# Two or four heads in one score product: the narrow key steps of the second attention

## The chip, the cores and the metric

One Trainium2 chip; the kernel runs on 8 of its cores, each with a quarter of the tokens of one of the two batch items in the second half of the layer. The metric is device time in microseconds (us) of the slowest core, and of several executions the median.

## The reference

A transformer layer: modulated layer norm, a causal attention of 16 heads of 16, a second modulated norm, a second causal attention of 16 heads of 64 with a low-rank key and value, and a mixture of experts. The part that the change touches, cut:

```python
kv = (kv_latent @ Wkvb).reshape(b, t, H, NOPE).transpose(0, 2, 1, 3)
q = concatenate([q_nope, rope(q_rope)]); k = concatenate([kv, rope(k_rope)])
att = einsum('bhqd,bhkd->bhqk', q, k) / sqrt(D)          # H = 16, D = 64, t = 2048
att = softmax(where(tril(ones((t, t))), att, -inf), axis=-1)
y = einsum('bhqk,bhkd->bhqd', att, v) ; y = y.transpose(0, 2, 1, 3).reshape(b, t, H * D)
return y @ Wo
```

## The kernel before

Five stages follow one another on each core: `project1`, `attention1`, `project2`, `attention2` and `experts`. Only `attention2` is changed. A core owns 512 queries (`OWN`): of every 128 tokens, 32 (`STEP`). With Wkvb folded into the queries, all heads share the same keys.

`attention2` works through 4 groups of 4 heads. Its steps, and what the trace shows of them:

- R, row maxima: for each head and each 128 of its queries a product against 512 keys (TensorE, line 1432), whose maximum VectorE takes (1385, 1387 with the causal mask). 40 a group. In the groups after the first, the ninth is preceded by 24 products that only keep TensorE occupied (1431).
- M: the 16 x 128 maxima are turned (1436), negated by VectorE (1397), and stored by two DMAs of SP (1303) into a row of the queries (`q_shift`), so that the score product subtracts them. The first scores of a group wait for these stores.
- S, scores: key tiles of 128 keys from the last (kt = 15) to the first (kt = 0). Under causality the step kt concerns the 512 - 32 kt queries from `first_query(kt)` on. A step is two items (j = 0, 1) of two heads: for each head a mask product of 32 columns (1455), a product of the high halves with queries (1459) and one of the low halves (1460, `key_lo[r]`, different for heads of either parity), all into one bank of the four of `pS`. ScalarE takes the exponential of each head's bank into `prob` (1361). `prob` is a ring of 6 steps.
- V, values: one product a head (1472, arrays of 32 columns), once all four exponentials of the step are there.
- Sums: GpSimd adds `prob` into `zsum` for kt of 3 and more (1339). Z: TensorE adds up over keys with ones (1492, 1495), VectorE takes the reciprocal (1406) and multiplies (1409). A step's exponentials wait until values and sums of the step six before have been taken.
- A: at the end, products with Wo (58 to 60).

The order on TensorE is one list, written ahead of time: `order()` asks `Estimate`, a model of costs, which of the ready steps (maxima, scores, values, sums) to issue next. All engines walk the same list, so an instruction that waits holds back all that stand behind it on its engine. The maxima of the next group may enter the list once the group at work is 4 steps old (in group 0: from the start). SP loads the queries of the group after next (1290, six DMAs of 256 KB) once the last scores of a group are in, at that place of the list; the stores of M stand in the same queue.

The semaphores `s_psum` and `exp_ready` count banks of scores written and exponentials taken; before, both count 4 a step, which gives waits like this one (line 1471 and after):

```python
pe.wait_ge(exp_ready, HG * n + HG)
for h in range(HG):
    mm = pe.matmul(pO[32 * h:32 * h + 32, at:OWN], m.lat[:, kt, :], prob[:, n % RING, h, at:OWN], ...)
```

Of the kernel before, what the change touches and what calls it, by code (L numbers as in the profile page):

```python
# [25 lines left out]
P = 128  # L26
# [1066 lines left out]
def attention2(nc, d, m):  # L1093
# [6 lines left out]
    with ExitStack() as ctx:  # L1100
# [36 lines left out]

        FILLS, NEG_STORES, QUERY_LOADS = 8, 16 * 2, 16 * 6
# [6 lines left out]
        class Estimate:  # L1145
# [13 lines left out]
            def ready(self, item):  # L1159
                step, g = item[:2]  # L1160
                at = self.pe
                if step == "S":
                    at = max(at, self.s_free[self.s_used % NS], self.s_free[(self.s_used + 1) % NS] - 0.05)
                    if item[2:] == (KTILES - 1, 0):
                        at = max(at, self.shift[g])
                elif step == "V":
                    at = max(at, self.exp[item[1:]])
                    if item[2] == KTILES - 1:
                        at = max(at, self.copied)
                else:  # L1170
                    at = max(at, self.r_free[self.r_used % NR])
                    if step == "M":
                        at = max(at, self.full)
                    if step == "Z":
                        at = max(at, self.added[g, HELD], self.exp[g, 0])
                return at + self.SWITCH * (self.mode != self.MODES[step])

            def issue(self, item):
# [11 lines left out]
                if step == "S":  # L1190
                    kt, j = item[2:]
                    n = OWN - first_query(kt)
                    self.pe = at + 4 * (max(self.CYCLE * n, 0.06) + 0.02) + 0.05
# [4 lines left out]
                    for r in range(2):  # L1198
                        self.act += 0.1 + n / 1200
                        self.s_free[self.s_used % NS] = self.exp[g, kt] = self.act + self.HANDOVER  # L1200
                        self.s_used += 1
                    if j == J - 1 and (g, kt) in pool_add:
# [37 lines left out]
        def order():  # L1240
            scores = [("S", *step, j) for step in every_step for j in range(J)]
# [4 lines left out]
            while scores or values or side or sums:  # L1246
# [4 lines left out]
                if side and (side[0][0] in "MW" or side[0][1] <= max(0, steps_in - 8) // (J * KTILES) + 1):  # L1251
# [16 lines left out]
                steps_in += item[0] == "S"  # L1268
# [13 lines left out]
        bank_use = {x: n for n, x in enumerate(uses)}  # L1282

# [9 lines left out]
        def _(sp):  # L1293
# [3 lines left out]
            for item in program:  # L1297
# [7 lines left out]
                if step == "S" and item[2:] == (0, J - 1) and g + 2 < NG:  # L1305
                    sp.wait_ge(s_psum, HG * KTILES * (g + 1))
# [4 lines left out]
        def _(pool):  # L1311
# [10 lines left out]
            for n, (g, kt) in enumerate(pool_steps):  # L1322
# [15 lines left out]
                pool.wait_ge(exp_ready, HG * step_no[g, kt] + HG)  # L1338
# [3 lines left out]
        def _(act):  # L1342
            for item in program:
                step, g = item[:2]
                if step == "S":
# [13 lines left out]
                    for h in (2 * j, 2 * j + 1):  # L1359
                        act.wait_ge(s_psum, HG * n + h + 1)  # L1360
                        act.activation(prob[:, n % RING, h, at:OWN], pS[:, (HG * n + h) % NS, at:OWN], ACT.Exp, scale=SCALE).then_inc(exp_ready, 1)  # L1361
# [53 lines left out]
        def _(pe):  # L1415
            for item in program:
# [27 lines left out]
                if step == "S":  # L1444
                    _, _, kt, j = item
                    n, at = HG * step_no[g, kt] + 2 * j, first_query(kt)
# [5 lines left out]
                    for r in range(2):  # L1452
                        if n + r >= NS:
                            pe.wait_ge(exp_ready, n + r - NS + 1)
                        pe.matmul(pS[:, (n + r) % NS, at:at + STEP], m.own_after[:, :], m.eye_half[:, 0, 0:STEP],
                                  start=True, stop=False, skip_group_check=True)
                    for r in range(2):
                        h, bank = slot(2 * j + r), (n + r) % NS
                        pe.matmul(pS[:, bank, at:OWN], key_hi[:, keys], q_both[:, g % 2, h, at:OWN], start=False, stop=False, skip_group_check=True)  # L1459
                        pe.matmul(pS[:, bank, at:OWN], key_lo[r][:, keys], q_shift[:, g % 2, h, at:OWN],  # L1460
                                  start=False, stop=True, skip_group_check=True).then_inc(s_psum, 1)
                if step == "V":
# [7 lines left out]
                    pe.wait_ge(exp_ready, HG * n + HG)  # L1470
# [15 lines left out]
                if step == "Z":  # L1486
                    pe.wait_ge(exp_ready, HG * KTILES * (g + 1))
# [429 lines left out]
```

## Time and profile before

| | us |
|---|---|
| median of 3 runs (lowest, highest) | 969.3 (963.64, 971.47) |
| profiled execution | 970.87 |
| its span (slowest core, core 7) | 969.1 |
| spans of the eight cores | 955.0 to 969.1 |
| second attention on core 7, from the span's start | 650 to 893 |

Busy shares of the span on core 7: TensorE 85%, its weight loads 48%, VectorE 69%, ScalarE 48%, GpSimd 26%. In the profile PE is TensorE, PEld its weight load, DVE VectorE, ACT ScalarE, POOL GpSimd, SP the engine that issues DMAs. Times in a timeline are microseconds from the span's start. The ends of products are modelled and products overlap, so what one costs is read from the start of one to the start of the next. The granted clock is 1.00 at 2.4 GHz and 0.5 at 1.2 GHz; a value between is a mean over the stretch.

### The profile page before, as it was taken

The numbers are of one execution on the slowest core, as the hardware profiler recorded it, in microseconds if no ns is written. First come the engines' busy times: TensorE is split into PE (matmuls) and PEld (weight loads), VectorE is DVE, ScalarE is ACT, GpSimd is POOL, SyncE is SP. The second block draws the span as 40 slices with busy tenths as digits, with TensorE's granted clock in tenths as the row PEclk, the third lists the DMA queues.
The fourth block names the chain that finished last, engine by engine and source line by source line (L and its number), as shares of the span: only waits on it lengthen the run. The fifth ranks groups of instructions, "written<-read, shape, count | busy, mean of one in ns | idle before, by whom it ended". The sixth has DMA issues, their size and how long they took to land. (4 is left out here: it accounts for less than half of the span.)

```text
span 969.1 us, 14854 instructions; the slowest of 8 cores (955.0 to 969.1 us)
## 1 busy us (share of the span) xinstructions
PE 823.9 (85%) x5604; PEld 461.8 (48%) x5604; DVE 670.1 (69%) x1395; ACT 462.0 (48%) x1011; POOL 249.6 (26%) x178
## 2 busy tenths in 40 slices
PE   4785738989999999999999876868999989998497
PEld 2573313343443434443443225643766647575376
DVE  5985828788988889978885738569464727602656
ACT  2230224646677676777667763110255425464141
POOL 4454000000010001000000214342384919373200
PEclk8885657779999999999999997889699979979598
DMA  6485980000270009102000002246002030000000
GB/s 206 153 244 126 183 101 1 1 2 2 41 93 1 1 2 117 17 2 54 28 1 2 1 1 87 69 150 158 14 2 67 1 66 2 1 2 1 1 0 23
DMA packets 31367, 48.95 MB, mean 51 GB/s; under 512 B 5664, under 2 KB 18112, under 8 KB 29888
## 3 DMA queue, kind: packets, MB, share of 16 engines
q1 hardware_dynamic: 31296, 48.01, 22.6%
q8 instruction: 44, 0.72, 0.3%
q14 instruction: 27, 0.22, 0.1%
HBM read 31.48 MB, written 13.11 MB: 46 GB/s over the span
## 5 line engine op out<-in xcount | busy, mean ns | idle before, releaser
L742 ACT ACTIVATE a_prob<-a_pS 128x512 f32<-128x512 f32 (+3 forms) x640 | 299.9, 535 | 192.2 <-PE a_pS L834 114.2
L763 DVE TENSOR_REDUCE a_rowmax<-a_pR 128x2 f32<-128x1024 f32 x192 | 229.8, 1222 | 57.9 <-PE a_pR L815 56.2
L834 PE MATMUL a_pS<-a_q,a_key 64*128 64x512 f32 (+3 forms) x640 | 192.1, 447 | 33.8 <-DMA a_q<-a_neg 18.1
L834 PEld LDWEIGHTS a_pS<-a_q,a_key 64*128 64x128 f32 x640 | 91.9, 195 | 168.1 <-ACT a_prob L742 141.4
L856 PE MATMUL a_pO<-a_prob,a_val 128*32 128x512 f32 (+3 forms) x1280 | 157.9, 570 | 0.9 <-ACT a_prob L742 0.9
L1361 ACT ACTIVATE a_prob<-a_pS 128x32 f32<-128x32 f32 (+15 forms) x256 | 89.9, 396 | 126.6 <-PE a_pS L1460 121.1
L815 PE MATMUL a_pR<-a_key,a_q 64*128 64x512 f32 (+3 forms) x640 | 141.5, 457 | 9.9 <-DVE a_rowmax L763 5.7
L1339 POOL TENSOR_TENSOR a_zsum<-a_zsum,a_prob 128x128 f32<-128x128 f32 (+12 forms) x52 | 109.6, 2108 | 96.7 <-ACT a_prob L1361 95.1
L767 DVE CUSTOM_DVE_ANT_0 a_pR<-a_pR,causal 128x128 f32<-128x128 f32 (+3 forms) x256 | 119.8, 513 | 21.1 <-PE a_pR L815 20.9
L718 POOL TENSOR_TENSOR a_out<-a_out,mod 128x256 f32<-128x256 f32 x16 | 11.7, 731 | 429.7 <-DVE a_out L789 429.7
L815 PEld LDWEIGHTS a_pR<-a_key,a_q 64*128 64x128 f32 x640 | 68.1, 205 | 64.9 <-DVE a_rowmax L763 30.1
L1459 PE MATMUL a_pS<-q_both,key_hi 128*128 128x32 f32 (+15 forms) x256 | 90.8, 364 | 0.0
L1460 PE MATMUL a_pS<-q_shift,key_lo 128*128 128x32 f32 (+15 forms) x256 | 82.7, 333 | 0.0
L1385 DVE TENSOR_REDUCE a_rowmax<-a_pR 128x1 f32<-128x512 f32 x96 | 61.9, 685 | 23.5 <-PE a_pR L1432 22.4
L1432 PE MATMUL a_pR<-key_hi,q_both 128*128 128x512 f32 x160 | 67.6, 465 | 0.0
L1406 DVE RECIPROCAL a_pR<-a_pR 128x512 f32<-128x512 f32 x4 | 13.5, 3366 | 77.4 <-PE a_pR L1495 77.4
L1460 PEld LDWEIGHTS a_pS<-q_shift,key_lo 128*128 128x128 f32 x256 | 55.0, 215 | 0.7
L1459 PEld LDWEIGHTS a_pS<-q_both,key_hi 128*128 128x128 f32 x256 | 53.7, 210 | 0.7
L1387 DVE CUSTOM_DVE_ANT_0 a_pR<-a_pR,own_causal 128x512 f32<-128x512 f32 x64 | 43.7, 704 | 10.2 <-PE a_pR L1432 9.4
L856 PEld LDWEIGHTS a_pO<-a_prob,a_val 128*32 128x32 f32 x1280 | 26.1, 110 | 36.0 <-ACT a_prob L742 25.7
L841 PE MATMUL a_pS<-eye_half,after_half 64*128 64x64 bf16 x512 | 43.1, 198 | 0.0
L1472 PE MATMUL a_pO<-a_prob,lat 128*32 128x32 f32 (+15 forms) x512 | 41.4, 415 | 0.0
(241 smaller groups left out, 1080.9 us busy)
## 6 DMA issues: line engine op xcount, KB each, us to landing
a_key<-mid_qk SPq DMA_DIRECT2D x18, 256.0 KB, 11.5
a_q<-mid_qk SPq DMA_DIRECT2D x18, 256.0 KB, 11.6
mid_qk<-p_qk_hi SPq DMA_DIRECT2D x16, 256.0 KB, 3.7
mid_qk<-p_qk_lo SPq DMA_DIRECT2D x16, 256.0 KB, 5.0
p_x<-in_x_dram SPq DMA_DIRECT2D x4, 512.0 KB, 8.9
mid_u<-p_x SPq DMA_DIRECT2D x4, 512.0 KB, 4.6
p_x<-mid_u SPq DMA_DIRECT2D x4, 512.0 KB, 11.6
q_both<-mid_q SPq DMA_DIRECT2D x8, 256.0 KB, 5.2
```

Source lines behind the costliest of these rows:

```text
L742: act.activation(prob[:, n % 4, h, at:GT], pS[:, (HG * n + h) % NS, at:GT], ACT.Exp).then_inc(exp_ready, 1)
L763: dve.tensor_reduce(rowmax[:, c % 2, :, j, t, kc], pR[:, bank, :, 0:n], axis=AX.X, op=ALU.max).then_inc(r_read, 1)
L767: last = dve.tensor_tensor_reduce(out=pR[:, bank, half, 0:n], in0=pR[:, bank, half, 0:n], in1=m.causal[:, GT - n:GT], scale=1.0, scalar=-3 ...
L815: mm = pe.matmul(pR[:, bank, half, 0:n], q[g % 2][half][rows64, j, at:at + P], key[g % 2][rows64, j, GT * kc:GT * kc + n], start=True, sto ...
L834: mm = pe.matmul(pS[:, (n + r) % NS, at:GT], key[g % 2][rows64, j, P * kt:P * kt + P], q[g % 2][r][rows64, j, c * GT + at:(c + 1) * GT], s ...
L856: mm = pe.matmul(pO[32 * h:32 * h + 32, at:GT], val[g % 2][:, kt, h, :], prob[:, n % 4, h, at:GT], start=(kt == 0), stop=kt == 4 * c + 3)
L1339: pool.tensor_tensor(zsum[:, g % 2, :, at:OWN], zsum[:, g % 2, :, at:OWN], prob[:, slot, :, at:OWN], ALU.add).then_inc(z_added, 1)
L1361: act.activation(prob[:, n % RING, h, at:OWN], pS[:, (HG * n + h) % NS, at:OWN], ACT.Exp, scale=SCALE).then_inc(exp_ready, 1)
L1385: dve.tensor_reduce(result, pR[:, bank, :], axis=AX.X, op=ALU.max).then_inc(r_read, 1)
L1432: pe.matmul(pR[:, bank, :], q_both[:, g % 2, slot(h), P * t:P * t + P], key_hi[:, GT * kc:GT * kc + GT], start=True, stop=True).then_inc(r ...
L1459: pe.matmul(pS[:, bank, at:OWN], key_hi[:, keys], q_both[:, g % 2, h, at:OWN], start=False, stop=False, skip_group_check=True)
L1460: pe.matmul(pS[:, bank, at:OWN], key_lo[r][:, keys], q_shift[:, g % 2, h, at:OWN], start=False, stop=True, skip_group_check=True).then_inc ...
```

## The change

In the steps with kt of 12 and more (128 queries or fewer) the four heads of a group share one bank: one mask product over 4 x 32 columns, one high product over four times the queries, two low products (one for each parity) over twice the queries, and one exponential. In kt 8 to 11 (160 to 256 queries) two heads of the same parity share a bank: one mask, one high and one low product over both, one exponential, and two such items a step. In kt 0 to 7 each head keeps its own bank; the four products of an item are as before. Scores now begin at column 0 of a bank. The waits count banks (`banks_upto`) instead of four a step, and `Estimate` prices the new items, so that the order may differ.

```diff
+        def slots_by_bank(kt):
+            if OWN - first_query(kt) <= P:
+                return [[(0, 1, 2, 3)]]
+            if OWN - first_query(kt) <= 2 * P:
+                return [[(0, 1)], [(2, 3)]]
+            return [[(0,), (2,)], [(1,), (3,)]]
...
                 if step == "S":
-                    at = max(at, self.s_free[self.s_used % NS], self.s_free[(self.s_used + 1) % NS] - 0.05)
+                    for n, _ in enumerate(slots_by_bank(item[2])[item[3]]):
+                        at = max(at, self.s_free[(self.s_used + n) % NS] - 0.05 * n)
...
-                    self.pe = at + 4 * (max(self.CYCLE * n, 0.06) + 0.02) + 0.05
+                    item_banks = slots_by_bank(kt)[j]
+                    products = 3 if len(item_banks[0]) == HG else 2 * len(item_banks)
+                    self.pe = at + products * (max(self.CYCLE * n * len(item_banks[0]), 0.15) + 0.02) + 0.06
...
-                    for r in range(2):
-                        self.act += 0.1 + n / 1200
+                    for slots in item_banks:
+                        self.act += 0.1 + n * len(slots) / 1200
...
-            scores = [("S", *step, j) for step in every_step for j in range(J)]
+            scores = [("S", *step, j) for step in every_step for j in range(len(slots_by_bank(step[1])))]
...
-                if side and (side[0][0] in "MW" or side[0][1] <= max(0, steps_in - 8) // (J * KTILES) + 1):
+                if side and (side[0][0] in "MW" or side[0][1] <= max(0, steps_in - 4) // KTILES + 1):
...
-                steps_in += item[0] == "S"
+                steps_in += item[0] == "S" and last_item(item)
...
+        bank_slots = lambda bank, count, n: pS[:, bank % NS, 0:count * n].rearrange("p (h n) -> p h n", h=count)
...
-                if step == "S" and item[2:] == (0, J - 1) and g + 2 < NG:
-                    sp.wait_ge(s_psum, HG * KTILES * (g + 1))
+                if step == "S" and item[2] == 0 and last_item(item) and g + 2 < NG:
+                    sp.wait_ge(s_psum, banks_upto[g, 0])
                     load_group(sp, g + 2)
...
-                pool.wait_ge(exp_ready, HG * step_no[g, kt] + HG)
+                pool.wait_ge(exp_ready, banks_upto[g, kt])
...
-                    for h in (2 * j, 2 * j + 1):
-                        act.wait_ge(s_psum, HG * n + h + 1)
-                        act.activation(prob[:, n % RING, h, at:OWN], pS[:, (HG * n + h) % NS, at:OWN], ACT.Exp, scale=SCALE).then_inc(exp_ready, 1)
+                    by_slot = prob[:, n % RING].rearrange("p (j r) n -> p r j n", r=2)
+                    for bank, slots in enumerate(slots_by_bank(kt)[j], first_bank[item]):
+                        act.wait_ge(s_psum, bank + 1)
+                        both, columns = slots[-1] // J - slots[0] // J + 1, slice(slots[0] % J, slots[-1] % J + 1)
+                        result = by_slot[:, slots[0] // J:slots[-1] // J + 1, columns, at:OWN]
+                        scores = bank_slots(bank, len(slots), OWN - at).rearrange("p (r j) n -> p r j n", r=both)
+                        act.activation(result, scores, ACT.Exp, scale=SCALE).then_inc(exp_ready, 1)
...
-                    for r in range(2):
-                        if n + r >= NS:
-                            pe.wait_ge(exp_ready, n + r - NS + 1)
-                        pe.matmul(pS[:, (n + r) % NS, at:at + STEP], m.own_after[:, :], m.eye_half[:, 0, 0:STEP],
+                    for bank, slots in enumerate(item_banks, first_bank[item]):
+                        if bank >= NS:
+                            pe.wait_ge(exp_ready, bank - NS + 1)
+                        corner = bank_slots(bank, len(slots), OWN - at)[:, :, 0:STEP]
+                        pe.matmul(corner, m.own_after[:, :], m.eye_half[:, 0, 0:STEP].unsqueeze(1).broadcast_to([P, len(slots), STEP]),
                                   start=True, stop=False, skip_group_check=True)
-                    for r in range(2):
-                        h, bank = slot(2 * j + r), (n + r) % NS
-                        pe.matmul(pS[:, bank, at:OWN], key_hi[:, keys], q_both[:, g % 2, h, at:OWN], start=False, stop=False, skip_group_check=True)
-                        pe.matmul(pS[:, bank, at:OWN], key_lo[r][:, keys], q_shift[:, g % 2, h, at:OWN],
-                                  start=False, stop=True, skip_group_check=True).then_inc(s_psum, 1)
+                    for bank, slots in enumerate(item_banks, first_bank[item]):
+                        result = bank_slots(bank, len(slots), OWN - at)
+                        pe.matmul(result, key_hi[:, keys], q_both[:, g % 2, slots[0]:slots[-1] + 1, at:OWN], start=False, stop=False, skip_group_check=True)
+                        for r in sorted({slot // J for slot in slots}):
+                            mine = [slot for slot in slots if slot // J == r]
+                            place = slice(slots.index(mine[0]), slots.index(mine[-1]) + 1)
+                            mm = pe.matmul(result[:, place], key_lo[r][:, keys], q_shift[:, g % 2, mine[0]:mine[-1] + 1, at:OWN],
+                                           start=False, stop=True, skip_group_check=True)
+                        mm.then_inc(s_psum, 1)
```

## Rows read from the trace of the kernel before

**Rows 1.** The page's first line: the span

```profile
span 969.1 us, 14854 instructions; the slowest of 8 cores (955.0 to 969.1 us)
```

**Rows 2.** Busy time by stage: us from start, engines' busy us, PEclk (granted clock), DMA

```profile
650.00:893.00 243.00, 231.43 (x1732) 149.68 (x1732) 126.71 (x244) 94.85 (x265) 133.02 (x68) 0.90 0.13 31
```

**Rows 3.** The same view inside the second attention, cut by groups of heads

```profile
681.00:694.00 13.00, 12.91 (x64) 10.44 (x65) 2.21 (x5) 2.70 (x12) 2.17 (x3) 0.51 0.01 1
694.00:728.00 34.00, 34.00 (x278) 23.33 (x277) 22.16 (x44) 19.60 (x52) 26.76 (x11) 1.00 0.01 2
728.00:741.00 13.00, 13.00 (x142) 7.02 (x134) 1.85 (x1) 4.30 (x18) 2.46 (x4) 1.00 0.52 123
741.00:781.00 40.00, 40.00 (x311) 27.57 (x309) 29.74 (x60) 19.89 (x50) 32.84 (x13) 1.00 0.08 17
781.00:800.00 19.00, 15.19 (x115) 8.97 (x113) 2.78 (x3) 4.70 (x18) 2.17 (x3) 0.73 0.25 51
840.00:862.00 22.00, 22.00 (x186) 16.55 (x179) 4.05 (x2) 10.38 (x35) 9.76 (x8) 0.69 0.00 1
```

**Rows 4.** Timeline of TensorE, score products: start us, duration us, line, output, inputs, shape

```profile
701.91 0.22 PE L1455 MATMUL a_pS<-eye_half,own_after 128*128 128x32 bf16 x2
...
702.54 0.39 PE L1432 MATMUL a_pR<-key_hi,q_both 128*128 128x512 f32 x1
...
706.86 0.21 PE L1455 MATMUL a_pS<-eye_half,own_after 128*128 128x32 bf16 x2
706.92 0.39 PE L1459 MATMUL a_pS<-q_both,key_hi 128*128 128x320 f32 x1
707.15 0.31 PE L1460 MATMUL a_pS<-q_shift,key_lo 128*128 128x320 f32 x1
707.29 0.31 PE L1459 MATMUL a_pS<-q_both,key_hi 128*128 128x320 f32 x1
...
725.43 0.47 PE L1459 MATMUL a_pS<-q_both,key_hi 128*128 128x512 f32 x1
725.75 0.39 PE L1460 MATMUL a_pS<-q_shift,key_lo 128*128 128x512 f32 x1
725.98 0.40 PE L1459 MATMUL a_pS<-q_both,key_hi 128*128 128x512 f32 x1
...
728.34 0.21 PE L1455 MATMUL a_pS<-eye_half,own_after 128*128 128x32 bf16 x2
...
728.86 0.21 PE L1455 MATMUL a_pS<-eye_half,own_after 128*128 128x32 bf16 x2
...
787.66 0.24 PE L1455 MATMUL a_pS<-eye_half,own_after 128*128 128x32 bf16 x2
```

**Rows 5.** Waits, narrow steps of groups 0 and 1: us in total, times, longest

```profile
PEld a_pS L1455 <- ACT a_prob L1361: 1.4, 6, 0.3
...
PEld a_pS L1455 <- ACT a_prob L1361: 1.3, 2, 0.7
```

**Rows 6.** Instructions by form, second attention: exponentials; count, busy us, mean ns, idle before

```profile
L1361 ACT ACTIVATE a_prob<-a_pS 128x512 f32<-128x512 f32 x16 | 8.5, 596 | 6.3 <-PE a_pS L1460 6.3
...
L1361 ACT ACTIVATE a_prob<-a_pS 128x128 f32<-128x128 f32 x16 | 4.0, 277 | 13.6 <-PE a_pS L1460 13.4
```

**Rows 7.** Instructions by form, second projection: products of four pieces and of one

```profile
L58 PE MATMUL p_pR<-p_xT_hi,p_wq_lo 128*128 128x512 f32 x32 | 13.8, 430 | 3.4 <-DVE p_xT_lo L1020 3.0 <-DVE p_early L1037 0.5
...
L58 PE MATMUL p_pR<-p_xT_hi,p_wk_lo 128*128 128x512 f32 x16 | 6.9, 430 | 1.8 <-DVE p_early L1037 1.8
```

**Rows 8.** Timeline around the ends of groups 0 and 1, all engines

```profile
720.79 0.27 PE L1436 MATMUL a_pR<-eye,a_fullmax 128*16 128x128 f32 x1
...
727.71 0.69 SPq L1290 DMA_DIRECT2D q_shift<-mid_q  x1
...
780.58 1.40 SPq L1303 DMA_DIRECT2D q_shift<-a_neg  x2
...
786.73 0.24 PE L1455 MATMUL a_pS<-eye_half,own_after 128*128 128x32 bf16 x2 [3.81 <-DMA q_shift<-a_neg]
```

More of the change, by code:

```diff
@@ L1136, in attention2 @@
         SPLIT_AT = KTILES // 2
+        def slots_by_bank(kt):
[4 more added lines that the diff above has]
+            return [[(0,), (2,)], [(1,), (3,)]]
+        first_bank, banks_upto, banks = {}, {}, 0
+        for number, kt in every_step:
+            for j, item_banks in enumerate(slots_by_bank(kt)):
+                first_bank["S", number, kt, j] = banks
+                banks += len(item_banks)
+            banks_upto[number, kt] = banks
+        last_item = lambda item: item[3] == len(slots_by_bank(item[2])) - 1
         FILLS, NEG_STORES, QUERY_LOADS = 8, 16 * 2, 16 * 6
@@ L1197, in issue @@
                     self.act = max(self.act, free, self.pe + self.LATENCY)
-                    for r in range(2):
-                        self.act += 0.1 + n / 1200
+                    for slots in item_banks:
+                        self.act += 0.1 + n * len(slots) / 1200
                         self.s_free[self.s_used % NS] = self.exp[g, kt] = self.act + self.HANDOVER
                         self.s_used += 1
-                    if j == J - 1 and (g, kt) in pool_add:
+                    if last_item(item) and (g, kt) in pool_add:
                         self.pool = max(self.pool, self.act + self.HANDOVER) + 0.2 + n / 116
@@ L1445, in _ @@
                     _, _, kt, j = item
-                    n, at = HG * step_no[g, kt] + 2 * j, first_query(kt)
+                    at, item_banks = first_query(kt), slots_by_bank(kt)[j]
                     if kt == KTILES - 1 and j == 0:
@@ L1469, in _ @@
                         pe.matmul(pO[:, :], none[:, 0:P], none[:, :], start=True, stop=False, skip_group_check=True)
-                    pe.wait_ge(exp_ready, HG * n + HG)
+                    pe.wait_ge(exp_ready, banks_upto[g, kt])
                     for h in range(HG):
@@ L1486, in _ @@
                 if step == "Z":
-                    pe.wait_ge(exp_ready, HG * KTILES * (g + 1))
+                    pe.wait_ge(exp_ready, banks_upto[g, 0])
                     pe.wait_ge(z_added, pool_add[g, HELD] + 1)
```

## The prediction, made before the changed kernel was run

> **What bounds the kernel now.** I read the page first: the slowest core spans 969.1 us [rows 1], and its profiled execution took 970.87 us; the difference of 1.8 us lies outside the span and is not touched. Then I cut the span into stages. The second attention runs from 650 to 893 us: TensorE is busy 231.43 of 243 us, ScalarE 94.85, VectorE 126.71, GpSimd 133.02 [rows 2]. Everything behind it needs its output, so what it saves moves the end. A busy TensorE need not be a full one, so I cut the stage further, by its four groups of heads [rows 3]. The score steps of group 0 begin at 681, of group 1 at 728, of group 2 at 787, of group 3 soon after 840. Between 694 and 781 TensorE has no gap at all, while VectorE is busy 29.74 of 40 us and GpSimd 32.84 of 40. The granted clock is 1.00 (2.4 GHz) in most of it, but 0.51 in 681 to 694, and a mean of 0.73 in 781 to 800 and of 0.69 in 840 to 862. Worked out with levels 1 and one half, that is 12.7 us, 19 x 0.27 x 2 = 10.3 us and 22 x 0.31 x 2 = 13.6 us at 1.2 GHz. The reader is to see an engine that works through a list in order, and whose list contains many short products.
>
> How short products cost is in the timeline of single products [rows 4]. An item (two heads: two masks, four products) with 32 queries takes 0.52 us from its first mask to the next mask (728.34 to 728.86), one with 256 queries 0.63 (701.91 to 702.54). Eight times the columns cost a fifth more: below 256 columns a product costs about 0.11 us whatever its width. The six widths between, read the same way, give 0.51, 0.53, 0.55, 0.56, 0.57 and 0.58. Above 256 it follows the columns: 0.14 with 320 (707.15 to 707.29), 0.23 with 512 (725.75 to 725.98). The masks take 0.06 (706.86 to 706.92). The first product behind a mask takes 0.09 more than the others (0.23 with 320, 0.32 with 512), which I read as a wait for its weights.
>
> **The change, part by part.** Steps are named by key tile kt, with n = 512 - 32 kt queries.
>
> Four heads together (kt 15 to 12, n = 32 to 128). A step was two items; it becomes one mask of 128 columns, one product of 4n columns and two of 2n. With first products of 0.15, 0.20, 0.26 and 0.32 (128 and 256 columns are placed between 0.11 and 0.23, 384 between 0.23 and 0.32) and 0.11 or 0.12 for each of the other two, the steps cost 0.06 + 0.15 + 0.22 = 0.43, then 0.48, 0.54 and 0.61, against 1.04, 1.02, 1.06 and 1.10 before. That saves 0.61 + 0.54 + 0.52 + 0.49 = 2.16 us. The wider mask streams 96 columns more, 0.04 us each at 2.4 GHz: 2.0 us a group remain.
>
> Two heads together (kt 11 to 8, n = 160 to 256). An item becomes one mask and two products of 2n columns: 0.06 + 0.23 + 0.14 = 0.43 for kt 11, then 0.49, 0.55 and 0.61 (384 and 448 columns between 320 and 512), against 0.56, 0.57, 0.58 and 0.63. That is 0.26 for one item of each step, 0.52 for both, and 0.45 a group with the wider masks. Few products go here that were not already paid by the column.
>
> So 2.45 us a group, 9.8 us in four groups at 2.4 GHz. Steps with over 256 queries keep their products.
>
> The same at 1.2 GHz. The item with 32 queries takes 0.93 there (786.73 to 787.66 [rows 4, 8]). In groups 0 and 2 the first three steps run at that clock, in group 3 kt 12 to 8 do. There the saving doubles: 1.55 + 1.55 + 0.9 = 4.0 us more, if the clock rises as much earlier as the work does. If it rises at the same time of day, other work takes the freed slow time and the extra is 0. I take 2.0, and keep 0 and 4.0 for the range.
>
> Banks. An item took two of four score banks, so a step used all four, and TensorE waited for exponentials: 1.4 us in the narrow steps of group 0, 1.3 in those of group 1 [rows 5]. Now four narrow steps fit in the four banks. The waits of the two groups together bound the gain: 0 to 2.7, and I take 1.3, since the products behind (values) wait for the same exponentials.
>
> Exponentials. Four of 128 columns at 0.277 us become one of 512 at 0.596 [rows 6], and fewer instructions are issued. ScalarE is busy 40% of the stage, so this is worth nothing by itself; its cover is the wait for scores, which stays. Its scattered write could cost 0.5 us more before the wide one passed the four (4 x 0.277 = 1.11).
>
> The planner (the Estimate that writes the order) prices kt 15 to 13 at 0.57 to 0.60 instead of 0.74 and kt 7 and 6 a little dearer (0.74 an item for 0.61 and 0.66). Row maxima still enter after four steps. I cost the new order at 0, because the narrow steps lie ahead of the maxima and the dearer ones offset them. What it could cost is in the rivals.
>
> Sum: 9.8 + 2.0 + 1.3 = 13.1 us, between 9.8 and 9.8 + 4.0 + 2.7 = 16.5. From 970.9 that is 957.8 for the profiled execution. The median before is 1.6 us lower (969.3), so the forecast is 969.3 - 13.1 = 956.2, with 953 to 960 as the likeliest case's own range. About 1% is what a measurement of this kernel can tell from no change.
>
> **Wide patterns, a rule against the change.** A wide product reads its queries in separate pieces, one a head. Products of 512 columns that read four pieces of 128 (wq_lo, 0.430 us) and one piece (wk_lo, 0.430) cost the same in this trace [rows 7], so I cost the pieces at nothing. The wide mask also writes in pieces of 32 columns; no row shows that. The Trainium skill, PSUM — Partial Sum Buffer, Specifications, says that any non-contiguous access pattern in PSUM slows products significantly. By that rule the 48 wide masks would be slow, and the time would be that of the rival on patterns below.
>
> **Rivals.**
> The row maxima set the pace. The maxima of the next group, VectorE's work, must all end before that group's scores may start. If they and not TensorE's list set a group's length, then in groups 0 to 2 the 0.45 of the pairs and the bank waits bring nothing (2.7 us), and in group 0, whose maxima run from its start, its narrow steps neither (2.8): 7.6 to 10.4 left, about 960. Against it: VectorE idles a quarter of 741 to 781 [rows 3]. GpSimd's sums, 32.84 of 40 there, would bind only if that stretch shrank by 7 us.
>
> The stores come behind the loads. In group 1 the last scores came before the maxima were turned, so SP issued the next queries first; the stores of the maxima went out at 780.58 and TensorE stood until 786.73 (3.81 us of idle), and the clock was low afterwards [rows 3, 8]. In group 0 the maxima were turned at 720.79 and the loads came at 727.71, three steps later. If faster steps put the loads first there too, 3.8 us and half of 10.2 us at the low clock are lost: 956.2 + 8.9 = 965. Against it: a margin of 6.9 us.
>
> The clock stays up. The first steps of group 1 ran at 1.00, those of group 3 fell into a low stretch of 13.6 us [rows 3]. If it stayed up in group 3 as it did in group 1, half of that less the part already counted (0.5) comes back: about 950. For it: the same steps at the start of group 1 kept 1.00. Against: the values and sums that stand ahead of group 3's scores stay as they are.
>
> The clock stays down: slower. If TensorE, done sooner with the narrow scores, is left with gaps at the start of each group, and the clock is low through all of 728 to 741, 781 to 800 and 840 to 862, that is 13 + 8.7 + 8.4 = 30.1 us more at half speed and 15.1 us lost: 971. It decides from 26 us of additional low time. Against it: those stretches are dense, with values and sums waiting in the list.
>
> The patterns cost: the change doesn't do what it says. If each of the 48 wide masks takes 0.23 us, as a product of 512 columns, instead of 0.06, 8.2 us are given back: 964.
>
> **How the numbers follow.** Forecast 0.47; maxima 0.18; loads first 0.10; clock up 0.13; clock down 0.06; patterns 0.06. Faster by over 1% (below 959.6) is 0.42 of the forecast, 0.06 of the maxima, 0.01 of the loads and all of the clock up: 0.62. Slower by over 1% would need more than clock down's own sum: 0.05 with what I have not thought of. The rest, 0.33, is within 1%. The range 948 to 965 leaves out the clock down and the tails of the others.
>
> **What would show it.** In the profile after: 224 products fewer, masks included (128 from the steps of four heads, 96 from those of two), and 80 exponentials fewer; a step of kt 15 in about 0.45 us at the full clock; steps of kt 8 unchanged at 1.2; groups 0 to 3 each shorter by 2.5 to 4 us. A start of group 1 behind a wait on DMA would show the loads first; wide masks far over 0.1 us the patterns; a granted clock below 0.85 in the stage (0.90 now [rows 2]) the clock down. The forecast is wrong if the narrow steps shrink as said and the starts of the next groups do not move.

## The result and the profile after

The changed kernel is faster: the ratio of its time to that before is 0.9721 with a 95% interval of 0.9667 to 0.9775, about 942 us for 969. Forecast were 956.2, with a range of 948 to 965: the sign came, the size did not. (Three of the five executions of the changed kernel, 968 to 999 us long at a lower clock on some cores, are left out, as are such executions of the kernel before.) A second comparison, with six executions of the changed kernel for two, gave 0.9782 (0.9721 to 0.9842); the two overlap and leave a gain of 21 to 27 us.

The page of the changed kernel opens with the span, which stands for [rows 1], and with TensorE's busy time and instructions:

```profile
span 940.3 us, 14326 instructions; the slowest of 8 cores (935.4 to 940.3 us)
## 1 busy us (share of the span) xinstructions
PE 789.7 (84%) x5380; PEld 428.6 (46%) x5380; DVE 669.0 (71%) x1395; ACT 451.4 (48%) x931; POOL 249.6 (27%) x178
```

Busy time by stage and by group of heads, core 6, in the columns of [rows 2]. The first row is the second attention, the others answer to [rows 3]: the starts of groups 0, 1, 2 and 3, with the body of group 0 as the second of them:

```profile
645.00:867.00 222.00, 208.31 (x1509) 124.08 (x1509) 126.74 (x245) 85.39 (x187) 133.00 (x68) 0.95 0.14 34
669.00:682.00 13.00, 10.61 (x37) 6.83 (x38) 8.34 (x22) 1.75 (x4) 2.70 (x4) 0.61 0.45 113
682.00:716.00 34.00, 34.00 (x261) 22.28 (x258) 21.84 (x44) 17.96 (x40) 26.20 (x11) 1.00 0.01 1
716.00:729.00 13.00, 13.00 (x123) 6.17 (x116) 3.69 (x2) 4.32 (x11) 4.35 (x5) 1.00 0.52 123
768.00:787.00 19.00, 14.68 (x110) 8.09 (x109) 6.29 (x9) 6.37 (x14) 7.09 (x7) 0.82 0.13 27
825.00:847.00 22.00, 22.00 (x198) 14.85 (x195) 4.05 (x2) 15.75 (x38) 19.86 (x12) 1.00 0.00 1
```

The stage takes 222 us where it took 243, at a granted clock of 0.95 where it was 0.90. The start of group 3 runs at 1.00; in [rows 3] it had 0.69. Group 2 still starts with TensorE idle and with a clock below 1.

The steps themselves, from the timeline (a step of kt 15 at 1.2 GHz, an item of kt 11, then kt 15 and 14 of group 1 at 2.4 GHz, and the queue of SP around the start of group 2):

```profile
675.44 0.27 PE L1480 MATMUL a_pS<-eye_half,own_after 128*128 128x128 bf16 x1 [0.56 <-DMA q_shift<-a_neg]
...
676.11 0.77 PE L1456 MATMUL a_pR<-key_hi,q_both 128*128 128x512 f32 x1
...
684.30 0.20 PE L1480 MATMUL a_pS<-eye_half,own_after 128*128 128x64 bf16 x1
...
684.72 0.20 PE L1480 MATMUL a_pS<-eye_half,own_after 128*128 128x64 bf16 x1
...
716.27 0.23 PE L1480 MATMUL a_pS<-eye_half,own_after 128*128 128x128 bf16 x1
716.31 0.31 PE L1484 MATMUL a_pS<-q_both,key_hi 128*128 128x128 f32 x1
716.46 0.36 PE L1488 MATMUL a_pS<-q_shift,key_lo 128*128 128x64 f32 x2
716.74 0.85 PE L1501 MATMUL a_pO<-a_prob,lat 128*32 128x384 f32 x8
717.53 0.23 PE L1480 MATMUL a_pS<-eye_half,own_after 128*128 128x128 bf16 x1
...
718.03 0.91 PE L1501 MATMUL a_pO<-a_prob,lat 128*32 128x416 f32 x8
...
764.43 1.26 SPq L1310 DMA_DIRECT2D q_both<-mid_q  x2
765.74 1.82 SPq L1323 DMA_DIRECT2D q_shift<-a_neg  x2
...
772.33 0.29 PE L1480 MATMUL a_pS<-eye_half,own_after 128*128 128x128 bf16 x1 [4.32 <-DMA q_shift<-a_neg]
```

Kt 15 takes 0.47 us (716.27 to 716.74; forecast 0.43) and 0.67 at 1.2 GHz, where two items took 1.86 [rows 4, 8]. Kt 14 takes 0.50 (forecast 0.48), an item of kt 11 takes 0.42 (0.43). A wide mask is followed by its product after 0.04 us (716.27 to 716.31), where the two narrow masks of an item took 0.06 together [rows 4]. The wait ahead of group 2 is still there, 4.32 us for 3.81 [rows 8]: SP's loads stand ahead of the stores, and the first mask follows 6.6 us behind the issue of these.

To compare stages rather than whole executions, each core's trace was cut at the first score mask of each group. Medians of the eight cores: group 0 took 46.2 us before and 40.7 after, group 1 58.2 and 55.9, group 2 56.8 and 53.0, group 3 (to the copy of its output) 39.3 and 30.2. What lies behind hardly moves (84.6 and 85.0). **Stage time** below is the time from a core's first product of row maxima to its last instruction: 315.1 before, 294.5 after. **Low time** is the sum of the stretches at 1.2 GHz in a core's clock records that touch the time between the first score and the last copy of outputs, each counted whole: 34.1 and 17.1. Half of it bounds what the lower clock costs, as a product at 1.2 GHz takes at most twice its time at 2.4 (the step of kt 15 0.67 us for 0.47). It comes near where TensorE is busy (before, cores 3 and 5 lack the 13.7 us of group 3, and their stage is 6 us shorter than that of cores 1 and 2), and is too much where TensorE waits in part of a stretch, as ahead of groups 0 and 2.

The stage thus gained 20.6 us in the median, and 23.8 from the slowest core before to the slowest after (318.4 and 294.6). The rest of the first comparison lies ahead of it: the slowest core began its row maxima at 650.7 us before and at 645.7 after, with the same code in front; the medians are 648.0 and 642.6. The profile of the kernel before points to a source. On all eight cores it has 85 to 102 us, in the first 210, at a granted clock of 0.81, neither of the two levels; neither profile of the changed kernel has any. Core 7 before and core 6 after:

```profile
45.00:79.00 34.00, 28.35 (x148) 24.36 (x146) 27.20 (x51) 10.55 (x18) 12.92 (x9) 0.81 0.82 249
0.00:212.00 212.00, 149.68 (x820) 85.26 (x820) 152.39 (x316) 66.44 (x135) 53.81 (x41) 0.73 0.49 116
```

```profile
0.00:212.00 212.00, 143.97 (x830) 81.42 (x830) 155.16 (x329) 68.02 (x138) 53.83 (x41) 0.80 0.50 116
```

In the other profiles, too, this start differs from core to core and from one execution to the next, between 639 and 666 us. It is not the change's.

### The profile page after: what moved, and what is told of

Its sections match the earlier page's. It is cut to its first block and busy times, and to the rows that moved or that the text cites. A ratio compares the mean times of both kernels' runs of the same rounds, so it can differ in the third digit from the quotient of the medians.

```text
span 940.3 us, 14326 instructions; the slowest of 8 cores (935.4 to 940.3 us)
## 1 busy us (share of the span) xinstructions
PE 789.7 (84%) x5380; PEld 428.6 (46%) x5380; DVE 669.0 (71%) x1395; ACT 451.4 (48%) x931; POOL 249.6 (27%) x178
## 5 line engine op out<-in xcount | busy, mean ns | idle before, releaser
L834 PE MATMUL a_pS<-a_q,a_key 64*128 64x512 f32 (+3 forms) x640 | 188.3, 441 | 35.5 <-DMA a_q<-a_neg 19.7
L834 PEld LDWEIGHTS a_pS<-a_q,a_key 64*128 64x128 f32 x640 | 89.9, 191 | 166.1 <-ACT a_prob L742 137.9
L856 PE MATMUL a_pO<-a_prob,a_val 128*32 128x512 f32 (+3 forms) x1280 | 154.4, 558 | 1.1 <-ACT a_prob L742 1.1
L1385 ACT ACTIVATE a_prob<-a_pS 128x384 f32<-128x384 f32 (+9 forms) x176 | 78.8, 499 | 114.1 <-PE a_pS L1488 110.7
L1484 PE MATMUL a_pS<-q_both,key_hi 128*128 128x384 f32 (+9 forms) x176 | 70.7, 404 | 0.0
L1488 PE MATMUL a_pS<-q_shift,key_lo 128*128 128x320 f32 (+9 forms) x192 | 62.1, 341 | 0.0
L1501 PE MATMUL a_pO<-a_prob,lat 128*32 128x32 f32 (+15 forms) x512 | 40.6, 409 | 0.0
L1488 PEld LDWEIGHTS a_pS<-q_shift,key_lo 128*128 128x128 f32 x192 | 37.6, 200 | 0.9
L767 DVE DVE_READ_ACCUMULATOR2_ANT a_rowmax<- 128x1 f32 x256 | 36.5, 143 | 0.0
```

The source lines that it names most:

```text
L767: last = dve.tensor_tensor_reduce(out=pR[:, bank, half, 0:n], in0=pR[:, bank, half, 0:n], in1=m.causal[:, GT - n:GT], scale=1.0, scalar=-3 ...
L834: mm = pe.matmul(pS[:, (n + r) % NS, at:GT], key[g % 2][rows64, j, P * kt:P * kt + P], q[g % 2][r][rows64, j, c * GT + at:(c + 1) * GT], s ...
L856: mm = pe.matmul(pO[32 * h:32 * h + 32, at:GT], val[g % 2][:, kt, h, :], prob[:, n % 4, h, at:GT], start=(kt == 0), stop=kt == 4 * c + 3)
L1385: act.activation(result, scores, ACT.Exp, scale=SCALE).then_inc(exp_ready, 1)
L1484: pe.matmul(result, key_hi[:, keys], q_both[:, g % 2, slots[0]:slots[-1] + 1, at:OWN], start=False, stop=False, skip_group_check=True)
L1488: mm = pe.matmul(result[:, place], key_lo[r][:, keys], q_shift[:, g % 2, mine[0]:mine[-1] + 1, at:OWN], start=False, stop=True, skip_group ...
```

## The experiments

All figures are medians of the eight cores of one profiled execution, in us. (In "products apart", "kept busy" and "stores first in the kernel before" one core had 75 us at 1.2 GHz ahead of the stage and began it some 20 us late; the stage times leave that out.)

| kernel | group 0 | 1 | 2 | 3 | stage time | low time |
|---|---|---|---|---|---|---|
| before | 46.2 | 58.2 | 56.8 | 39.3 | 315.1 | 34.1 |
| changed | 40.7 | 55.9 | 53.0 | 30.2 | 294.5 | 17.1 |
| changed, again | 40.7 | 55.9 | 53.0 | 30.2 | 294.5 | 17.1 |
| order only | 47.0 | 58.3 | 58.3 | 39.1 | 317.4 | 39.3 |
| products apart | 46.4 | 57.6 | 56.2 | 37.1 | 311.0 | 34.1 |
| pairs only | 44.8 | 57.6 | 57.2 | 35.5 | 308.4 | 29.0 |
| fours only | 41.6 | 49.4 | 48.9 | 36.9 | 290.7 | 10.2 |
| group 3 apart | 40.6 | 55.4 | 53.2 | 39.1 | 301.8 | 29.0 |
| before, more products in group 3 | 46.9 | 58.1 | 57.9 | 36.6 | 314.2 | 25.6 |
| before, stores first | 46.5 | 54.5 | 53.5 | 39.3 | 308.3 | 27.3 |
| changed, stores first | 40.6 | 51.7 | 50.5 | 30.2 | 287.6 | 8.5 |
| the same, masks apart | 41.3 | 52.1 | 51.0 | 30.7 | 290.5 | 10.2 |
| the same, exponentials apart | 40.6 | 51.7 | 50.5 | 30.2 | 287.9 | 10.2 |
| the same, kept busy | 37.8 | 51.7 | 50.5 | 30.2 | 285.1 | 0.0 |

**The changed kernel again**, with no edit.

> The changed kernel once more, beside new runs of the kernel before. In the first pair of profiles the second attention starts 5 us earlier after the change, although nothing ahead of it was changed. If that is a difference of the executions, the kernel before now starts it as early, and the gain is 17 to 22 us; if the change really brings it, the gain is 25 to 29 us again. In the profile of the changed kernel no low clock is expected at the start of group 3, and the wait of group 2 for the stores of the row maxima stays at 4 us.

Measured: ratio 0.9782 (0.9721 to 0.9842), and the same stage to a tenth, with no low clock in group 3 and the wait at group 2 still there (4.2 us in the median). Its spans go from 934.3 to 940.6 us, as in the first profile; the new comparison puts the gain at 21 us, near that of the stage.

**Only the steps of four heads.**

```diff
             if OWN - first_query(kt) <= P:
                 return [[(0, 1, 2, 3)]]
-            if OWN - first_query(kt) <= 2 * P:
-                return [[(0, 1)], [(2, 3)]]
             return [[(0,), (2,)], [(1,), (3,)]]
```

> Only the steps with up to 128 queries (kt 15 to 12) keep the merged heads; kt 11 to 8 are as before. By the theory that shorter lists of products bring the gain in their own size: 2.0 of 2.45 us a group at 2.4 GHz are kept, so within 2 to 4 us of the full change. By the rival that the dense start of group 3 needs both (its steps kt 12 to 8 ran at 1.2 GHz before): the low stretch of group 3 is back, 13 us at half speed, and the time is 6 to 10 us over the full change.

Measured: ratio 0.9733 (0.9669 to 0.9797), not told apart from the full change; stage time 290.7, 3.8 us less than with the pairs. Neither theory had that. The low stretch of group 3 stays away without the pairs. And with other prices the planner turns group 2's maxima earlier against the scores, so the stores go out ahead of the loads: the wait at group 2 and its low stretch are gone, and that is worth more than the pairs. Against "stores first" below, which has the pairs and no such wait, this kernel's stage is 3.1 us longer. (Some of the later work moves from groups 1 and 2 into group 3 in this order.)

**Only the steps of two heads.**

```diff
-            if OWN - first_query(kt) <= P:
-                return [[(0, 1, 2, 3)]]
-            if OWN - first_query(kt) <= 2 * P:
+            if P < OWN - first_query(kt) <= 2 * P:
                 return [[(0, 1)], [(2, 3)]]
```

> Only kt 11 to 8 are merged, by two heads; kt 15 to 12 are as before. By the theory of sizes: 0.45 us a group and up to 0.9 where the clock is low, 2 to 3 us less than the kernel before. By the rival (what follows the narrowest steps decides the clock of group 3): the low stretch of group 3 is gone with the pairs alone, and the time is 8 to 12 us below the kernel before.

Measured: ratio 0.9918 (0.9867 to 0.9969), 8 us; stage time 6.7 less. In group 3 a low stretch of 6.8 us is left on all eight cores. So the size is nearer to the rival's, but the pairs only halve the stretch; the narrowest steps matter too.

**Only the new order**: products, banks and exponentials as before, put out in the order that the changed planner writes.

```diff
+        priced = slots_by_bank
+        slots_by_bank = lambda kt: [[(0,), (2,)], [(1,), (3,)]]
...
-        program = order()
+        program = [x for item in order() for x in
+                   ([(*item[:3], j) for j in range(J)] if item[0] == "S" and len(priced(item[2])) == 1 else [item])]
```

> The products, masks, banks and exponentials of the kernel before, in the order that the changed planner writes. By the theory that fewer products bring the gain: within 3 us of the kernel before, and the low stretch at the start of group 3 stays. By the rival that the new order brings a good part of it: 5 to 12 us faster, with no low stretch in group 3.

Measured: ratio 1.0017 (0.9972 to 1.0063), stage time 317.4, and a low stretch of 10 to 17 us in group 3 on all eight cores. The order brings nothing by itself.

**Products apart**: masks, banks, exponentials and order of the changed kernel, but two products a head.

```diff
-                        pe.matmul(result, key_hi[:, keys], q_both[:, g % 2, slots[0]:slots[-1] + 1, at:OWN], start=False, stop=False, skip_group_check=True)
...
+                        for place, mine in enumerate(slots):
+                            pe.matmul(result[:, place], key_hi[:, keys], q_both[:, g % 2, mine, at:OWN], start=False, stop=False, skip_group_check=True)
+                            mm = pe.matmul(result[:, place], key_lo[mine // J][:, keys], q_shift[:, g % 2, mine, at:OWN],
+                                           start=False, stop=True, skip_group_check=True)
```

> The changed kernel with its masks, banks, exponentials and order, but with two products for each head again, each into its own part of the shared bank. By the theory that the products bring the gain: most of it is lost, group 3 has its low stretch again, and the time is 12 to 20 us over the changed kernel. By the rival that shared banks and exponentials bring a good part: 4 to 10 us over it.

Measured: stage time 311.0, 16.5 us over the changed kernel, and low stretches in group 3 again, of 10 to 14 us, on five of eight cores; ratio to before 0.9968 (0.9920 to 1.0015). The products carry the gain. Masks, banks and exponentials together bring the 6.4 us between this kernel and the order alone, 2.6 of it low time.

**Group 3 apart**: the merged steps in groups 0 to 2 only.

```diff
-            if OWN - first_query(kt) <= P:
+            if g < NG - 1 and OWN - first_query(kt) <= P:
                 return [[(0, 1, 2, 3)]]
-            if OWN - first_query(kt) <= 2 * P:
+            if g < NG - 1 and OWN - first_query(kt) <= 2 * P:
                 return [[(0, 1)], [(2, 3)]]
```

> The heads are merged in groups 0 to 2 only; group 3 is as in the kernel before. By the theory that group 3's narrow products themselves come before its low clock: the stretch of 13 to 17 us at 1.2 GHz after its start is back, and group 3 takes 8 to 9 us more than in the changed kernel. By the rival that the clock depends on what came before (groups 0 to 2, their waits): no low stretch, and group 3 takes 3 us more.

Busy time of the 40 us ahead of the fall of the clock in group 3 and of the 20 behind it, core 0:

```profile
786.00:826.00 40.00, 40.00 (x325) 25.11 (x323) 27.23 (x51) 16.59 (x44) 22.31 (x11) 1.00 0.01 1
826.00:846.00 20.00, 20.00 (x152) 16.31 (x151) 0.45 (x1) 12.56 (x36) 15.48 (x9) 0.66 0.00 1
```

Measured: group 3 takes 39.1, 8.9 more than in the changed kernel, and the low stretch is back on all eight cores (0.66 to 0.76 in this window); ratio to before 0.9833 (0.9745 to 0.9920). What came ahead of group 3 is as in the changed kernel (on core 0 the same 1174 products in the same order from the first row maxima on), so the low clock does not come without group 3's own narrow products, and the rows show TensorE busy throughout, ahead of the fall and behind it. On the other cores, too, no gap of over 0.03 us stands in the 40 us ahead of the fall.

**More products in group 3** of the kernel before: zeros that the next mask discards.

```diff
+                        if g == NG - 1 and kt >= 12:
+                            pe.matmul(pS[:, (n + r) % NS, :], none[:, 0:P], none[:, :], start=True, stop=False, skip_group_check=True)
                         pe.matmul(pS[:, (n + r) % NS, at:at + STEP], m.own_after[:, :], m.eye_half[:, 0, 0:STEP],
```

> The kernel before with 16 products more: in group 3, ahead of each mask of kt 15 to 12, one product of 512 columns of zeros into the bank that the mask begins anew (0.21 us each, 3.4 us together). By the theory that the clock fell there because a run of short products left TensorE with few columns: the low stretch of group 3 is gone, half of 13.7 us comes back, and the kernel is 2 to 4 us faster than before although its list is longer. By the rival that only the length of the list counts: 3 to 4 us slower, and the low stretch stays.

The same 20 us of group 3, core 1, and three rows of its timeline:

```profile
838.00:858.00 20.00, 20.00 (x209) 14.41 (x204) 4.06 (x2) 10.49 (x41) 11.12 (x8) 1.00 0.01 2
```

```profile
841.39 0.39 PE L1456 MATMUL a_pS<-a_none 128*128 128x512 bf16 x1
841.62 0.18 PE L1457 MATMUL a_pS<-eye_half,own_after 128*128 128x32 bf16 x1
841.64 0.38 PE L1456 MATMUL a_pS<-a_none 128*128 128x512 bf16 x1
```

Measured: group 3 at 1.00 on all eight cores and 36.6 us long, 2.7 less than before although 16 products were added; stage time 314.2, the ratio 0.9959 (0.9915 to 1.0003) not told from 1. The length of the list does not set that clock; what stands in it does. On the two cores of the profile before that had no low stretch (3 and 5) group 3 took 33.4: 16 products of 0.21 to 0.23 us make that 36.8 to 37.1, close to this kernel's 36.6.

**Stores first**: SP issues the loads for the group after the next only behind the stores of the next group's maxima.

```diff
-                if step == "S" and item[2] == 0 and last_item(item) and g + 2 < NG:
-                    sp.wait_ge(s_psum, banks_upto[g, 0])
-                    load_group(sp, g + 2)
+                scored = scored | {g} if step == "S" and item[2] == 0 and last_item(item) else scored
+                stored = stored | {g} if step == "M" else stored
+                for done in sorted(scored):
+                    if done + 1 in stored and done + 2 < NG:
+                        scored = scored - {done}
+                        sp.wait_ge(s_psum, banks_upto[done, 0])
+                        load_group(sp, done + 2)
```

> The changed kernel with one order turned on SP's queue: the queries of the group after the next are loaded only after the stores of the next group's maxima. By the theory that these loads hold group 2 back: the wait of 4.3 us at its first mask is gone, its 6.8 us at 1.2 GHz with it, and from the first row maxima of the stage to the end it takes 286 to 289 us instead of 294.2. By the rival that the stores land late for another reason, or that the work only piles up elsewhere: 292 to 294.

The start of group 2, SP's queue and TensorE's first mask, and the busy times of its first 19 us, core 2:

```profile
770.28 1.40 SPq L1324 DMA_DIRECT2D q_shift<-a_neg  x2
771.72 0.64 SPq L1310 DMA_DIRECT2D q_shift<-mid_q  x1
...
773.29 0.23 PE L1485 MATMUL a_pS<-eye_half,own_after 128*128 128x128 bf16 x1
```

```profile
773.00:792.00 19.00, 18.84 (x167) 11.92 (x165) 9.77 (x17) 8.88 (x20) 13.41 (x9) 1.00 0.36 84
```

Measured: no wait at group 2, clock 1.00 behind it, stage time 287.6, 6.9 us under the changed kernel; ratio 0.9692 (0.9613 to 0.9770). Group 1 is 4.2 us shorter and group 2 2.5.

**Stores first in the kernel before**, the same edit there.

```diff
-                if step == "S" and item[2:] == (0, J - 1) and g + 2 < NG:
-                    sp.wait_ge(s_psum, HG * KTILES * (g + 1))
-                    load_group(sp, g + 2)
...
+                    if done + 1 in stored and done + 2 < NG:
+                        scored = scored - {done}
+                        sp.wait_ge(s_psum, HG * KTILES * (done + 1))
+                        load_group(sp, done + 2)
```

> The kernel before with the stores of the next group's maxima ahead of the loads on SP's queue, and nothing of the change. By the theory that the wait at group 2's start and the low clock behind it belong to SP's order and not to the products: the wait of 3.8 us and the 6.8 to 10.2 us at 1.2 GHz behind it are gone, 7 to 9 us less from the first row maxima to the end (306 to 308 instead of 315), and the low stretch of group 3 stays, since its narrow products stay. By the rival that in the longer list the narrow products of group 2 alone bring the low clock: only the wait goes, 311 to 312.

Measured: stage time 308.3, 6.8 less, and no low stretch in group 2 on seven of eight cores; that of group 3 stays on six. The wait and the clock behind it belong to SP's order and not to the change. The whole time did not follow: ratio 1.0057 (1.0004 to 1.0110). In the profiled execution core 5 began its row maxima at 666.0 us, the other seven by 648.2. It had run 75 us of the stage ahead at 1.2 GHz, and the slowest core sets the time. One core in each of two other kernels shows the same stretch; whether this kernel tends to it more, these runs don't settle.

**Masks apart**, on the kernel with the stores first.

```diff
-                        corner = bank_slots(bank, len(slots), OWN - at)[:, :, 0:STEP]
-                        pe.matmul(corner, m.own_after[:, :], m.eye_half[:, 0, 0:STEP].unsqueeze(1).broadcast_to([P, len(slots), STEP]),
-                                  start=True, stop=False, skip_group_check=True)
+                        for place in range(len(slots)):
+                            pe.matmul(bank_slots(bank, len(slots), OWN - at)[:, place, 0:STEP], m.own_after[:, :], m.eye_half[:, 0, 0:STEP],
+                                      start=place == 0, stop=False, skip_group_check=True)
```

> The kernel with the stores first, each wide mask again as masks of 32 columns, one a head: 80 products more. By the theory that a wide mask costs about as much as a narrow one, whatever its pieces: 80 x 0.06 = 4.8 us more than with wide masks, 292 us from the first row maxima to the end. By the rival that the pieces of a wide mask are dear (0.23 us each): 48 x 0.23 = 11.0 go and 128 x 0.06 = 7.7 come, 3 us less, 284.

Measured: 290.5, 2.9 us more; ratio to before 0.9793 (0.9713 to 0.9873). Groups 0 to 3 together take 2.1 us more for 80 masks more, 0.026 each; the rest lies outside them. That is less than the 0.06 of the theory, which is what two narrow masks take together [rows 4]. The wide masks save what the narrow ones cost; their pieces cost nothing that shows.

**Exponentials apart**, on the same kernel: one a head again.

```diff
-                        act.activation(result, scores, ACT.Exp, scale=SCALE).then_inc(exp_ready, 1)
+                        for place, mine in enumerate(slots):
+                            done = act.activation(by_slot[:, mine // J, mine % J, at:OWN], scores[:, place], ACT.Exp, scale=SCALE)
+                        done.then_inc(exp_ready, 1)
```

> The kernel with the stores first, one exponential for each head again: 80 more on ScalarE. By the theory that the exponentials are covered by the list of products: within 1 us of the shared ones, 287 from the first row maxima to the end. By the rival that the narrow steps now wait for exponentials (four of 32 to 128 columns take 0.8 to 1.1 us, a step of products 0.4 to 0.7): 2 to 4 us more, shown as waits of score products and of values for ScalarE.

Measured: 287.9, within 0.3 us, and groups 1 to 3 the same to a tenth. The narrow exponentials are covered.

**Kept busy**, on the same kernel: products that nobody reads where TensorE waits ahead of group 0; the first line stands in R (`ahead` is the program up to the first score), the second ahead of M's wait.

```diff
+                    keep_busy(item in ahead)
...
+                    keep_busy(10 * (g == 0))
...
+            def keep_busy(count):
+                for _ in range(count):
+                    pe.matmul(pS[:, NS - 1, 0:2 * P], m.eye_half[:, 0, :], m.eye_half[:, :, :], start=True, stop=True)
```

> The kernel with the stores first, and products that nobody reads (256 columns, 0.11 us each) where TensorE waits ahead of group 0: one ahead of each product of row maxima up to the first score, ten ahead of the turning of the maxima. By the theory that the waits there come before the 6.8 to 10.2 us at 1.2 GHz at group 0's start: that stretch is gone, half of it comes back, and from the first row maxima to the end it takes 282 to 284 us instead of 287. By the rival that the low clock there has another cause, or that the added products delay the maxima: 287 to 290.

Busy times around group 0's start on core 1, of the kernel with the stores first and of this one:

```profile
671.00:686.00 15.00, 12.71 (x60) 8.96 (x60) 7.63 (x20) 2.26 (x6) 3.45 (x4) 0.66 0.26 68
```

```profile
671.00:686.00 15.00, 15.00 (x116) 10.74 (x115) 10.79 (x23) 7.03 (x16) 11.05 (x8) 1.00 0.01 2
```

Measured: low time 0 on seven of eight cores, group 0 shorter by 2.8 us, stage time 285.1. The sign is the theory's and the size a little less (2.5 us for 8.5 of low time, in part of which TensorE had waited); the way to group 0's first score grew by 0.9. Ratio to before 0.9683 (0.9629 to 0.9737). Of the versions tried this has the shortest stage, 9.4 us under the changed kernel. The gain in the whole time over it is not resolved by these intervals.

## Why the prediction missed

**The sizes of the products were right.** 224 products and 80 exponentials fewer came exactly (5604 to 5380, 1011 to 931), the steps within 0.01 to 0.04 us. With half of the low time taken off each core, the stage went from 297.9 to 286.0 in the median: an estimate of 11.9 us at 2.4 GHz, where 9.8 and 1.3 for the banks had been forecast. Where neither wait nor low clock disturbs, a group saves 2.8 (group 1, stores first in both kernels), 3.0 (group 2, likewise) and 3.2 (group 3, against cores 3 and 5): 2.45 and a third of a microsecond to three quarters for what the banks and the masks bring. In group 1 the waits of mask weights for exponentials did not go (1.5 us after, 1.3 before [rows 5]); in group 0 they did, but for 0.2 of 1.4.

**The step that failed is the clock's**: the term "extra at 1.2 GHz", taken at 2.0 and bounded by 4.0. Measured are 17.0 us of low time less, so up to 8.5 us in the median, and up to 12.0 on the slowest cores (41.0 to 17.1). Two errors lie in it. First, it counted only the narrow steps' own saving at the lower clock, as though a stretch could do no more than shrink with its work. In group 3 the stretch vanished, on all eight cores. That was the rival "the clock stays up", and its price for group 3, 6.3 beside the 2.9 of the forecast (2.45 and half of 0.9), 9.2 together, is what group 3 lost (9.1). But it had a chance of 0.13. Second, the ground given against it was wrong: the values and sums ahead of group 3 are the same in "group 3 apart", where the low clock is back. The clock falls only where group 3 has its narrow score products, and merging them or putting wide products of zeros between them takes the fall away. They are needed for it, but not enough: the same ones kept 1.00 on some cores (two before, three in "products apart"). Two readings should have weighed more: the same steps of group 1 kept 1.00 in [rows 3], and in the profile before, cores 3 and 5 show 1.00 from 843 to 863 us where the other six show 0.62 to 0.75. The prediction read core 7 alone. What in those products the chip answers to, their number, width or weight loads, and what decides between cores with the same list, the runs don't separate.

**Groups 0 and 2** lost 5.5 and 3.8 us for the 3.9 and 3.2 forecast: low stretches of 13.7 to 17.1 and 6.8 to 10.2 us became 6.8 to 10.2 and 3.4 to 6.8. Group 1 lost 2.3 for 3.1, since the wait at its end grew by 0.5.

**Waits and the clock.** With the 4.32 us wait of group 2 gone the clock stays at 1.00 there, and with the waits ahead of group 0 filled it does on seven of eight cores. The low stretch of group 3 comes while the records show TensorE busy 40.00 of 40 us ahead of it and 20.00 of 20 in it. The Trainium skill, TensorE: Matmul & The Clock Gate, section "HAM oscillation — how this bites in real kernels", lays the fall of the clock in thin kernels to waits for DMA between bursts of products. Group 2, whose wait is on a DMA, agrees; group 3 does not.

**The other rivals.** The row maxima do not set the pace: group 0, to which that rival left nothing of the 2.8 us, lost 5.5, and with the stores first groups 1 and 2 lost 2.8 and 3.0, more than the 2.0 of their narrowest steps. The loads did not come first at group 1; where they did before, at group 2, they still do, and cost 6.9 us with the clock behind them. The clock did not stay down. The patterns cost nothing that shows: the rival had priced them at 8.2 us, and with masks of contiguous columns groups 0 to 3 were 2.1 us slower, not faster. So for these pieces of 32 columns the measurement differs from the rule of the Trainium skill (PSUM — Partial Sum Buffer, Specifications) that the prediction weighed. The planner's order, costed at 0, is worth nothing alone, but it decides which of SP's transfers comes first: in the kernel without the pairs the stores do, and its stage is shorter than the changed kernel's.

**The range** (948 to 965) ended where the clock stays up in group 3 and nothing else gains. The stage alone, by its median, gives 969.3 - 20.6 = 948.7. From the slowest core before to the slowest after, the pair of profiles has 23.8 us of stage and 5.0 of the earlier start, 28.8 together (969.1 to 940.3), and so the first measurement came out below the range. The 5.0 us were chance, neither forecast nor the change's.

## What to carry to other kernels

Price short products twice: by what they take at each clock level, and by what a run of them does to the level. A stretch at half clock over dense short products can vanish as a whole once they are merged, so give that case its full price and a chance from how many cores show the stretch at all. And look what an order puts on a DMA queue ahead of a store that TensorE waits for: here that cost 6.9 us, where the whole change saved an estimated 11.9 at the full clock.

## What the runs showed that was not expected

The granted clock fell to 1.2 GHz with TensorE busy throughout (40.00 of 40 us ahead of it; then 20.00 of 20 us at a mean of 0.66), and adding 16 products of zeros there made group 3 2.7 us shorter. And the start of the stage differs between cores of one execution by up to 26 us (640.1 to 665.9 in "kept busy"), with stretches of up to 75 us at 1.2 GHz on single cores ahead of it. So the stage time by core tells two versions apart (294.5 in both profiles of the changed kernel) where the slowest core's time leaves half a per cent open.
